# Two-layer attention with an adjacency matrix: value bias by VectorE, 512-wide products in the second layer, and a new order at the borders

## The edit

Four things are changed.

1. The value bias of layer 1 is no longer a product with a matrix of ones in `values`; it is loaded to all partitions, and VectorE adds it to the two PSUM banks of a pair of tiles before ScalarE and VectorE split them. Layer 2 keeps its product.
2. In layer 2, for all tiles but the last, the high part of the tile is multiplied with the high and the low values at once: one product of 512 columns into both halves of a bank where there were two of 256. ScalarE copies the low half out, VectorE adds the two halves.
3. The normalization of all rows but the last tile's goes from VectorE to ScalarE (scale and shift per row), with the shift worked out by two small operations on GpSimd.
4. The order is changed: of VectorE's and ScalarE's work in the opening, of values 8 and 9 (pair 4) beside the fold of the second layer's weights, of the splits at the border of the layers, and at the end.

```diff
             def add_bias(pair, bank_pair):          # new, VectorE
+                dve.wait_ge(v_made, pair + 1)
+                if pair == 0:
+                    dve.wait_ge(bv_row_loaded, DMA)
+                nc.vector.tensor_tensor(bank_pair[:, :, 0:D], bank_pair[:, :, 0:D],
+                                        bv_row[:].unsqueeze(1).to_broadcast([P, 2, D]), ALU.add).then_inc(v_biased, 1)
...
             def keep_v(layer, pair, bank_pair):     # ScalarE
-                act.wait_ge(v_made, layer * TILES // 2 + pair + 1)
+                if layer:
+                    act.wait_ge(v_made, TILES // 2 + pair + 1)
+                else:
+                    act.wait_ge(v_biased, pair + 1)
...
             def values(layer, pair, bank_pair):     # TensorE
-                        if i == 0:
-                            nc.tensor.matmul(bank_pair[:, k, 0:D], ones[:], bv_hl[:, layer], start=False, stop=False)
+                        if layer and i == 0:
+                            nc.tensor.matmul(bank_pair[:, k, 0:D], ones[:], bv_hl[:], start=False, stop=False)
...
             def make_rows(n):                       # TensorE
-                    pe.wait_ge(rows_kept, m - 1)
+                    pe.wait_ge(halves_added, m - 1)
+                wide = n < ALL - 1
+                both = psum[:, 6 + n % 2].rearrange("p (h c) -> p h c", h=2)
...
+                            j, at_rest = q * QUARTER + part, ring[:, jj % RING, b, part * P:(part + 1) * P]
+                            if b == 0 and wide:
+                                ins = nc.tensor.matmul(both, at_rest, v_hl[:, :, j], start=(j == 0), stop=False)
+                                continue
                             for a in range(2 - b):
-                                ins = nc.tensor.matmul(mixed_ps(n), ring[:, jj % RING, b, part * P:(part + 1) * P],
-                                                       v_hl[:, a, q * QUARTER + part], start=(q + b + part + a == 0),
-                                                       stop=(q == QUARTER - 1 and b == 1 and part == QUARTER - 1))
+                                ins = nc.tensor.matmul(mixed_ps(n), at_rest, v_hl[:, a, j], start=(j == 0 and b == 0 and a == 0),
+                                                       stop=(j == BLOCKS - 1 and b == 1))
...
+            def keep_low(n):                        # new, ScalarE
+                act.wait_ge(mixed, ENTRIES + (n - TILES + 1) * QUARTER)
+                if n >= TILES + 2:
+                    act.wait_ge(rows_kept, n - TILES - 1)
+                nc.scalar.activation(low_rows[:, n % 2], mixed_low_ps(n), ACT.Copy).then_inc(low_kept, 1)
+
+            def normalize(n):                       # new, ScalarE
+                k = n % GROUP
+                rows = rows_of(n)[:, k]
+                act.wait_ge(shift_made, n - TILES + 1)
+                nc.scalar.activation(rows, rows, ACT.Identity, bias=shift[:, k:k + 1], scale=inv_std[:, k:k + 1]).then_inc(normed, 1)
...
             def keep_rows(n):                       # VectorE
-                dve.wait_ge(mixed, ENTRIES + m * QUARTER)
-                nc.vector.scalar_tensor_tensor(rows, mixed_ps(n), 0.0, rows, ALU.max, ALU.add).then_inc(rows_kept, 1)
+                if n < ALL - 1:
+                    dve.wait_ge(low_kept, m)
+                    nc.vector.tensor_tensor(low_rows[:, n % 2], mixed_ps(n), low_rows[:, n % 2], ALU.add).then_inc(halves_added, 1)
+                    dve.wait_ge(halves_added, m)
+                    sums = low_rows[:, n % 2]
+                else:
+                    dve.wait_ge(mixed, ENTRIES + m * QUARTER)
+                    sums = mixed_ps(n)
+                nc.vector.scalar_tensor_tensor(rows, sums, 0.0, rows, ALU.max, ALU.add).then_inc(rows_kept, 1)
...
             for n in range(TILES + GROUP, ALL):     # ScalarE, a tile of layer 2
                     copy_own(n - 1)
+                keep_low(n - ROWS_LAG - 1)
                 quarters_of(n - ROWS_LAG)
                 softmax(n)
                 keep_rest(n - 2)
+                normalize(n - ROWS_LAG - 1)
...
             def rows_tile(n):                       # VectorE, a tile of layer 2
                 keep_rows(n - ROWS_LAG - 1)
-                if n > TILES + ROWS_LAG + 1:
-                    normalize(n - ROWS_LAG - 2)
                 find_max(n)
                 turn_tile(n - 2)
                 finish(n)
...
             fold(1)                                 # TensorE, the middle of layer 1
             fold_biases(1)
+            pe.wait_ge(r_kept, 8)
+            values(0, 4, first_pair)
             for c in range(CHUNKS - 1):
                 score(LAG, c)
+            pe.wait_ge(m_lo, 4)
             fold_const(1)
-            pe.wait_ge(m_lo, 4)
-            values(0, 4, first_pair)
             score(LAG, CHUNKS - 1)
```

More of the change, by code:

```diff
@@ L91, in two_layer_attention @@
         ones = sb("ones", [P, P], F32R)
-        bv_hl = sb("bv_hl", [P, LAYERS, D], F32R)
+        bv_hl = sb("bv_hl", [P, D], F32R)
+        bv_row = sb("bv_row", [P, D])
         b_col = sb("b_col", [P, LAYERS, 2, CC])
@@ L108, in two_layer_attention @@
         minus_half = sb("minus_half", [P, GROUP])
+        minus_one = sb("minus_one", [P, GROUP])
+        shift = sb("shift", [P, GROUP])
         eps = sb("eps", [P, GROUP])
@@ L120, in two_layer_attention @@
         wres_hl = flat[:, 12 * D:16 * D].rearrange("p (h c n) -> p h c n", h=2, c=CC)
-        bv_raw = y[0:2, 0:LAYERS]
-        bv_hi, bv_lo = (q_hl[0:2, 1, 0, c].rearrange("p (l n) -> p l n", l=LAYERS) for c in range(CC))
+        bv_raw = y[0:2, 0]
+        bv_hi, bv_lo = (q_hl[0:2, 1, 0, c, 0:D] for c in range(CC))
         scratch = nc.dram_tensor("band_scratch", (SLOTS, CHUNKS, P, BANK), F32).ap()
@@ L135, in fold_ps @@
         def fold_ps(layer):
-            return psum[:, 2:4] if layer == 0 else first_pair
+            return psum[:, 2:4] if layer == 0 else second_pair
         def bias_ps(layer):
-            return psum[:, 0, :] if layer == 0 else second_pair[:, 0, :]
+            return psum[:, 0, :] if layer == 0 else second_pair[:, 0, WIDE:]
         def piece(n, q):
@@ L169, in stored_of, with mixed_low_ps @@
             return stored[n % (2 * GROUP) // 2]
+        low_rows = turned[:, GROUP - 1, 2].rearrange("p (k c) -> p k c", k=2)
         def mixed_ps(n):
             return psum[:, 6 + n % 2, 0:D]
+        def mixed_low_ps(n):
+            return psum[:, 6 + n % 2, D:2 * D]
         def rest_ps(n):
@@ L178, in two_layer_attention @@
         bres_loaded, bv_split, bv_made = sem("bres_loaded"), sem("bv_split"), sem("bv_made")
+        bv_row_loaded, v_biased = sem("bv_row_loaded"), sem("v_biased")
         qk_loaded = [sem(f"qk_loaded{i}") for i in range(LAYERS)]
@@ L205, in two_layer_attention @@
         pool_lo, dve_lo, rows_kept = sem("pool_lo"), sem("dve_lo"), sem("rows_kept")
+        low_kept, halves_added = sem("low_kept"), sem("halves_added")
+        mean_negated, shift_made, last_normed = sem("mean_negated"), sem("shift_made"), sem("last_normed")
         z_kept, rest_turned, rest_kept = sem("z_kept"), sem("rest_turned"), sem("rest_kept")
@@ L312, in _ @@
             store(ALL - 2, 1)
-            sp.wait_ge(normed, TILES)
+            sp.wait_ge(last_normed, 1)
             for i in range(BANDS // 2):
@@ L324, in _ @@
             pool.memset(eps[:], EPS).then_inc(consts_made, 1)
+            pool.memset(minus_one[:], -1.0).then_inc(consts_made, 1)
             pool.memset(bv_hl[:].bitcast(F32), 0.0).then_inc(consts_made, 1)
-            for i, b in enumerate((rows[0], rows[2])):
-                pool.dma_start(bv_raw[:, i], b.partition_broadcast(2)).then_inc(bv_loaded, DMA)
+            pool.dma_start(bv_raw, rows[2].partition_broadcast(2)).then_inc(bv_loaded, DMA)
+            pool.dma_start(bv_row[:], rows[0].partition_broadcast(P)).then_inc(bv_row_loaded, DMA)
             def split_x(g):
@@ L345, in inverse_std @@
                 pool.tensor_tensor(inv_std[:, at], var_eps[:, at], minus_half[:, at], ALU.pow).then_inc(std_made, 1)
+                if n < ALL - 1:
+                    pool.tensor_tensor(shift[:, at], mean_var[:, at, 0], minus_one[:, at], ALU.mult).then_inc(mean_negated, 1)
+                    pool.wait_ge(std_made, m)
+                    pool.wait_ge(mean_negated, m)
+                    pool.tensor_tensor(shift[:, at], shift[:, at], inv_std[:, at], ALU.mult).then_inc(shift_made, 1)
             def add_x(g):
@@ L359, in _ @@
             split_x(2)
-            pool.wait_ge(consts_made, 4)
+            pool.wait_ge(consts_made, 5)
             for jj in range(ENTRIES):
@@ L388, in keep_fold @@
                 act.wait_ge(folded, 2 * layer + 2)
+                if layer:
+                    act.wait_ge(bias_folded, layer + 1)
                 nc.scalar.activation(m_hl[:, layer, 0], ps[:, :, 0:D], ACT.Copy).then_inc(m_hi, 1)
@@ L402, in split_bv @@
             def split_bv():
```

(95 more changed lines are left out.)

## The program it belongs to

```python
def _layer(x, cooccur, wq, bq, wk, bk, wv, bv, scale):
    q = x @ wq.T + bq
    k = x @ wk.T + bk
    v = x @ wv.T + bv
    att = jax.nn.softmax(jnp.einsum('ac,bc->ab', q, k) * scale, axis=-1)
    att = att + cooccur
    return jax.nn.relu(att @ v)
h = _layer(x, adj, wq0, bq0, wk0, bk0, wv0, bv0, 1/16) + (x @ wres.T + bres)
h = _layer(h, adj, wq1, bq1, wk1, bk1, wv1, bv1, 1/16) + h
out = _layernorm(x + h)          # mean and variance over the 256 features
```

## Baseline

| what | value |
|---|---|
| median of three executions | 451.93 us |
| the profiled execution, its own time | 451.84 us |
| span in its profile | 450.0 us |
| TensorE products busy | 437.4 us (97%) |
| VectorE busy | 344.9 us (77%) |
| ScalarE busy | 261.3 us (58%) |
| GpSimd busy | 184.9 us (41%) |

### Profiler output for the unedited kernel

How to read it: one execution, slowest core, us unless ns; L and a number is a source line. 1 busy time by engine, 2 the same in 40 slices (tenths; PEclk the granted TensorE clock), 3 DMA queues, 4 the chain that set the end, 5 groups by cost and what they waited for, 6 DMA issues and landing times.

```text
span 450.0 us, 7104 instructions
## 1 busy us (share of the span) xinstructions
PE 437.4 (97%) x2436; PEld 381.1 (85%) x2436; DVE 344.9 (77%) x622; ACT 261.3 (58%) x419; POOL 184.9 (41%) x172
## 2 busy tenths in 40 slices
PE   8899999999999999999999999999999999999995
PEld 7788887888888888888689889999899999999985
DVE  3767997887588678799944699688788878888883
ACT  4656566576356665693532668466566657666560
POOL 1200002253344444456783004555274416444785
PEclk9999998999999999999999999999999999999999
DMA  8939888888688878997031488989878897888421
GB/s 259 227 95 243 240 251 237 237 237 223 168 221 232 230 197 241 243 244 171 0 95 47 138 255 225 252 237 245 241 206 245 226 245 201 228 230 251 134 72 47
DMA packets 47043, 90.21 MB, mean 200 GB/s; under 512 B 9372, under 2 KB 19488, under 8 KB 42912
## 3 DMA queue, kind: packets, MB, share of 16 engines
q1 hardware_dynamic: 46288, 89.62, 74.6%
q10 hardware_dynamic: 656, 0.14, 0.1%
q0 software_dynamic: 64, 0.00, 0.0%
HBM read 63.25 MB, written 25.69 MB: 198 GB/s over the span
## 4 chain that ended last, share of the span: by engine, by line
PE 77%; DVE 13%; DMA 2%; ACT 2%; issue 2%; POOL 1%; SPq 1%; POOLq 0%; DVEq 0%; ACTq 0%
PE psum L1027 35%; PE psum L1076 18%; PE psum L1047 16%; PE psum L1004 4%; PE psum L994 3%; DVE mix L736 3%; DVE chunk_max L706 3%; DMA turned<-wv0T 2%; DVE turned L768 2%; ACT probs L471 1%; DVE probs L730 1%; POOL ring L337 1%; PE psum L1008 1%; DVE x_hl L680 1%; PE psum L1059 1%
## 5 line engine op out<-in xcount | busy, mean ns | idle before, releaser
L337 POOL TENSOR_TENSOR ring<-turned,ring 128x512 fp32r<-128x512 f32 x120 | 156.1, 1333 | 235.8 <-ACT ring L462 235.8
L1027 PE MATMUL psum<-x_hl,q_hl 128*128 128x512 f32 x768 | 182.6, 393 | 1.6 <-ACT probs L471 1.3
L1027 PEld LDWEIGHTS psum<-x_hl,q_hl 128*128 128x128 f32 x768 | 143.8, 189 | 31.9 <-issue 2.7
L471 ACT ACTIVATE probs<-psum,exp_bias 128x2048 f32<-128x2048 f32 x32 | 63.1, 1972 | 94.3 <-DVE exp_bias L716 94.3
L706 DVE TENSOR_REDUCE chunk_max<-psum 128x1 f32<-128x512 f32 x128 | 83.7, 683 | 25.6 <-PE psum L1027 25.3
L1076 PE MATMUL psum<-v_hl,ring 128*128 128x256 f32 x768 | 96.2, 285 | 1.0 <-ACT ring L462 0.6
L1076 PEld LDWEIGHTS psum<-v_hl,ring 128*128 128x128 f32 x768 | 93.2, 191 | 1.7 <-ACT ring L462 0.8
L1047 PE MATMUL psum<-ring,v_hl 128*128 128x512 f32 x384 | 90.2, 390 | 1.2 <-DVE ring L774 1.1
L480 ACT ACTIVATE bands<-mix 32x512 f32<-32x512 f32 x124 | 78.0, 629 | 20.9 <-DVE mix L736 18.6
L736 DVE SCALAR_TENSOR_TENSOR mix<-probs,inv_sum,mix 128x512 f32<-128x512 f32 x124 | 87.0, 764 | 1.1
L1047 PEld LDWEIGHTS psum<-ring,v_hl 128*128 128x128 f32 x384 | 71.7, 188 | 17.4 <-DVE ring L774 1.5
(11 more groups left out here) (78 smaller groups left out, 228.5 us busy)
## 6 DMA issues: line engine op xcount, KB each, us to landing
mix<-adj SPq DMA_DIRECT2D x128, 256.0 KB, 5.3
band_scratch<-mix SPq DMA_DIRECT2D x60, 192.0 KB, 2.9
bands<-band_scratch SPq DMA_DIRECT2D x60, 192.0 KB, 2.9
band_scratch<-mix SPq DMA_DIRECT2D x60, 128.0 KB, 3.1
bands<-band_scratch SPq DMA_DIRECT2D x60, 128.0 KB, 2.7
band_scratch<-mix SPq DMA_DIRECT2D x60, 64.0 KB, 2.7
bands<-band_scratch SPq DMA_DIRECT2D x60, 64.0 KB, 2.7
y<-x_columns SPq DMA_DIRECT2D x8, 256.0 KB, 3.2
```

Source lines behind the costliest of these rows:

```text
L337: pool.tensor_tensor(ring_block(jj, 1), turned_block(jj), ring_block(jj, 0).bitcast(F32), ALU.subtract).then_inc(pool_lo, 1)
L471: nc.scalar.activation(to, of, ACT.Exp, bias=exp_bias[:, n % 2:n % 2 + 1], scale=1.0, accum_out=row_sum[:, n % 2:n % 2 + 1]).then_inc(expe ...
L1027: ins = nc.tensor.matmul(psum[:, c, :], q_hl[:, gg % 2, a, jc, t * P:(t + 1) * P], x_hl[:, b, jc, c * BANK:(c + 1) * BANK], start=(i == 0 ...
```

## A guess before measuring

The prediction took TensorE to bound the kernel nearly everywhere. It summed 451.9 - 5.0 - 2.0 - 1.5 + 1.5 - 0.3 = 444.6 us and said 445.0 us, between 442.5 and 449.0 us.

## On the chip

Slower: a run takes 1.0% more time than it did.

The changed kernel takes 456.27 us (median of eight executions, 453.38 to 458.25), against 451.81 us (451.01 to 452.15) before: 1.0100 times as long, interval [1.0076, 1.0124]. It is slower by 4.5 us where 6.9 us less was forecast. Its executions spread over 4.9 us, those of before over 1.1 us; the fastest had a mean granted TensorE clock of 1.000 (as a share of full speed), the two slowest 0.982 and 0.987.

What follows compares the result with a forecast made beforehand.

Steps and rivals of the forecast that it cites:

- TensorE bounds the kernel nearly everywhere: Layer 2 stretch: TensorE busy for all 40 us, VectorE for 32.9 us, ScalarE for 24.4 us.
- The first layer, a net gain of 2.0 us: Layer 1: sixteen bias products leave, 2.0 us, and a 1.5 us wait; VectorE's adds give back 1.5 us.
- The price of an add: Layer 1, VectorE: eight adds on 128x512 in PSUM, nearest row 681 ns, about 5.5 us in all.
- The 1.5 us wait: Layer 1: the wait for the split bias before the first values goes, saving 1.5 us.
- The wide products, 5.0 us: Layer 2, 15 of 16 tiles: a 248 ns pair becomes 227 ns, 21 ns saved 240 times, 5.0 us.
- The 124 ns: Time of one 256-wide product, from 88 products in 10.91 us of the chain.
- The 227 ns: Time of one 512-wide product, from 19 products in 4.32 us of the chain.
- No cost for layer 2's new work outside TensorE: Ends of tiles: VectorE waits perhaps 1 us of a 12 us tile, with 7.1 us spare in 40; no cost.
- The new orders, 0.3 us: Reordering in the middle and at the end, counted as 0.3 us saved.
- The rival named: VectorE-ScalarE round trip exceeds 2.1 us spare per tile; 12 tiles grow 0.8 us, about 454 us; slower by over 0.2%: 0.07.

Runs made afterwards that it cites:

- second layer's part alone: Wide products, low-half copy and normalization on ScalarE, shift on GpSimd, end's new order, against the kernel before; layer 1 and border as before: 451.39 us, 0.9992.

## Review

### Why the prediction was wrong

The forecast was 445.0 us, 6.9 us less; the change made it 456.27 us, 4.5 us more. **The main cause is the first layer's bias on VectorE**: with it put back as a product on TensorE, and all else of the change kept, the kernel took 448.84 us, 0.9942 times before [0.9927, 0.9958], against 1.0100 [1.0076, 1.0124]. That is about 7 us. It falls into three parts, as the corrections were made one after the other (1.0100, then 1.0018, 0.9979 and 0.9942 times before):

- A circle of waits at tile 1, 3 to 4 us. ScalarE's split of the values waits for VectorE's add, which stands behind tile 0's combination (its scaling and the adding of the adjacency matrix); ScalarE's copies and its high part of the next value weights stand behind those values; VectorE stands 3.93 us for that high part with the scores ready; TensorE waits 3.35 us, and the granted clock is halved for 3.4 us behind that. Moving VectorE's low part of those weights behind tile 1's maxima and combination, with no work removed, gave 453.16 us; TensorE's wait fell to 0.20 us and the half clock was gone.
- The 128 KB broadcast of the bias row, about 2 us. Issued at 2.1 us it competes with the first loads: x was split from 10.1 us instead of 7.4, and tile 0's scores began 2.0 us later. Issued after x, they began at 17.17 us as before (17.05). By medians this part is less sharp: alone it gave 455.42 us, an interval that overlaps the changed kernel's; on top of the moved split it gave 450.49 us, 0.9979 times before against 1.0018, or 1.8 us.
- The adds themselves, 1.7 us net of the products saved. With both corrected the kernel took 450.49 us, still above 448.84 us. ScalarE waited 20.2 us in all for the adds, up to 6.77 us for one that came late in VectorE's queue; that this is the way to TensorE is read from one trace and no run separates it.

The steps of the prediction:

- "TensorE bounds the kernel nearly everywhere": right for layer 2 (busy 40 of 40 us before and after), and the reason why small savings there arrive. In the first 100 us it is true only while the circle of scores, maxima, exponential and next scores is kept going in time.
- The first layer, a net gain of 2.0 us (2.0 for the products, 1.5 for the wait on the split bias, less 1.5 because two adds fill VectorE's spare time from 40 to 60 us): this is the step that failed. The price of an add was right (681 ns read, 0.69 us measured). What it costs is not its length but where it stands: it was put between TensorE and ScalarE, in the queue of an engine that was busy for 18.79 of 20 us and takes its work in order. A sum of busy time cannot see that; after the change VectorE was less busy in that stretch (16.03 instead of 18.79 us), because it waited. The broadcast load was not in the sum at all, though the diff shows it. The 1.5 us wait did go, but behind the later start.
- The wide products, 5.0 us: right in sign, mis-sized. A pair is 240 ns and the wide product 232 ns, 8 ns and not 21, so 2.1 us in 15 tiles. The 124 ns came from 88 products of the chain's end, with TensorE's pauses for low parts in them; a whole tile in the chain's middle (5.75 us for 48) gives 120 ns. The 227 ns came from the scores' products; this one moves two strips of 256, and its own figure is 232 ns. The Trainium skill (TensorE: Matmul & The Clock Gate, Back-to-back issue gap) gives N/2.4 + 2.5 ns from one isolated product to the next. By that a pair would win 2.5 ns, an estimate of 0.6 us in all; the traces show more for each product and 8 ns for the pair, and the measurement decides.
- No cost for layer 2's new work outside TensorE (ScalarE copies the low half, VectorE adds the halves, ScalarE normalizes): right in the tiles (VectorE waited 19.9 us in all for the low halves, 1.3 us a tile, and TensorE's waits show none for it), wrong at the end. The second layer's part alone took 451.39 us, 0.9992 times before [0.9976, 1.0007], with 2.05 us won by the last tile's scores and 0.1 us left at the last product. GpSimd waits for moments and works out deviation and shift ahead of the low parts that TensorE needs. With the low parts first TensorE's 3.6 us of such waits went and its last product came 3.0 us earlier, but normalization and stores then set the end, at 451.53 us.
- The new orders, 0.3 us: too little. The kernel with the bias product and all the rest of the change is 0.5%, some 2.3 us, faster than the second layer's part alone. Their traces put 1.3 us of it before tile 14 of layer 1 (its scores at 179.85 against 181.12 us) and another 1.2 us at the border (tile 17's at 246.74 against 249.24 us, 2.5 us apart).
- The rival named, a round trip between VectorE and ScalarE in layer 2 that slows each tile and gives about 454 us, was not what made the kernel slower: layer 2's part alone costs nothing that is shown (0.9992). The loss came where the prediction had counted a gain.

So the 4.5 us are -0.4 us (second layer's part, 0.9992), -2.3 us (orders, from there to 0.9942) and +7.1 us (bias by VectorE, from there to 1.0100). These are steps from one measured kernel to the next, so they must add up, and their sum is no check of its own. Part of the changed kernel's spread is open: its executions differ in how long the clock is halved (mean clock 0.982 to 1.000), and the runs do not show why the same 2.2 us wait for a low part near the end is followed by a half clock in one kernel and not in another.

### What to carry over

Moving work off the bounding engine is priced by the queue that it joins: find what stands behind it there, and who waits for the result, before adding up busy time. Where two engines wait for each other in turn, look for an instruction that nobody needs soon (here a split of weights used 200 us later) and put it behind what the next stage needs. A new load in the opening can hold up the loads that start the kernel, though another engine's queue issues it.

### What the runs showed of the hardware

- A broadcast of a 1 KB row to 128 partitions by GpSimd's queue (128 KB) took 6.4 us from issue to landing, and 8.8 us where it was issued at 13.4 us, behind x. Beside the early one the 256 KB loads of x took 6.4 us instead of 4.7, and the 768 KB ones 10.7 instead of 8.3. By its bytes it should be small, an estimate of 0.5 us: 128 KB at the 244 GB/s that the core moved in the first 22 us of the kernel before. The Trainium skill (DMA: Bandwidth & Descriptors, Issuing engines are not separate DMA queues) says that the queues of all issuing engines run on the same 16 DMA engines and interleave; these rows agree that another queue is no protection. Why it costs more than its bytes no run here shows.
- A half-clock stretch of 3.4 us followed TensorE's 3.35 us wait at tile 1 in both traces that had that wait, and none stood at tile 1 in the five traces of part changes and corrections that had it not. TensorE's 2.2 us wait for a low part near the end was followed by one in four traces and not in two. A wait of 0.99 us at 69 us was followed by one in the kernel before, and the same wait (0.98 and 0.99 us) by none in the two kernels that kept its first layer.
- Back-to-back products of 256 columns took 118 to 120 ns each (0.47 us for four, 5.75 us for 48), of 512 columns 227 ns (4.32 us for 19), and 232 ns where the moving operand is two strips of 256 and the product alternates with narrow ones (3.72 us for 16); which of the two makes the 5 ns is not shown.
